# The first five of 64 samples normalised by token, and the statistics of the others stored, spread and used in other slots

### What is the reference?

```python
def _ada_ln(x, c, W_ss, b_ss):                  # layer 0, on x and on the context
    mu = jnp.mean(x, axis=-1, keepdims=True)
    var = jnp.mean((x - mu) ** 2, axis=-1, keepdims=True)
    h = (x - mu) / jnp.sqrt(var + EPS)
    ss = jax.nn.silu(c) @ W_ss + b_ss
    scale, bias = jnp.split(ss, 2, axis=-1)
    return (1.0 + scale)[:, None, :] * h + bias[:, None, :]
...
# layer 0: x = x + attend(ada_ln(x) Wq, ada_ln(ctx) Wkv) Wp              64 samples, 128 x 256 each
# layer 1: x = x + g_sa * (self attention of modulated layernorm(x))     16 heads of 16
# layer 2: x = x + cross attention(layernorm(x), ctx)
# then:    x = x + g_ff * (gelu(modulated layernorm(x) @ fc1) @ fc2)     256 -> 1024 -> 256
```

### Which lines change?

`BY_TOKEN` goes from 2 to 5, so samples 2, 3 and 4 also go by token. For samples 5 and up the statistics are turned on VectorE ahead of the residual (it was behind the normalisation), and stored by GpSimd early in the same slot 3n-4 (it was at that slot's end). They are read back to all partitions in that slot (it was 3n-3), and `x_T` and `ctx_T` are loaded at the end of slot 3n-5 (it was 3n-3).

```diff
--- before.py
+++ after.py
@@ -40,7 +40,7 @@
 STEP = 3
 PERIOD = 5
 SLOTS = STEP * (B - 1) + 18
-BY_TOKEN = 2
+BY_TOKEN = 5
 SPLIT = B - 3
 RAW = 6
 SCALE = HD ** -0.5
@@ -123,6 +123,17 @@
         return n
     n = single(19, slot)
     return n if n is not None and n < SPLIT else None
+
+
+def by_token(slots, slot):
+
+    n = single(-slots, slot)
+    return n if n is not None and 2 <= n < BY_TOKEN else None
+
+
+def use(n):
+
+    return (n - BY_TOKEN) // 2 + 1
 
 
 def inputs_ahead(slots, slot):
@@ -532,7 +543,7 @@
             def store_stats(n):
 
                 pool.wait_ge(in_st_turned, n - BY_TOKEN + 1)
-                after(pool, in_rows_loaded[n % 2], 32 * (n // 2 - 1))
+                after(pool, in_rows_loaded[n % 2], 32 * (use(n) - 1))
                 nc.gpsimd.dma_start(in_dram[n % 2].rearrange("j (k i) -> k j i", k=4), in_stT[:, :]).then_inc(in_st_stored, 16)
 
             def spread_stats(n):
@@ -547,10 +558,10 @@
             def normalize_input(n, j):
 
                 rows_n, centred, raw = in_rows[n % 2], (x_centred, c_centred)[j], (xrT[n % 2], crT[n % RAW])[j]
-                pool.wait_ge(in_rows_loaded[n % 2], 32 * (n // 2))
+                pool.wait_ge(in_rows_loaded[n % 2], 32 * use(n))
                 pool.wait_ge(t0_copied, n)
                 if j == 0:
-                    pool.wait_ge(xrT_loaded[n % 2], 16 * (n // 2))
+                    pool.wait_ge(xrT_loaded[n % 2], 16 * use(n))
                 else:
                     pool.wait_ge(crT_loaded[n % RAW], 16 * (n // RAW + 1))
                 nc.gpsimd.tensor_tensor(in_hnT[:, j, :, :], raw[:, :, :], rows_n[:, j:j + 1, :].to_broadcast([P, KT, P]),
@@ -574,24 +585,26 @@
                     move_attention(slot - 1, *task_n(slot))
                 if task_i(slot) is not None:
                     input_base(task_i(slot))
-                if inputs_ahead(3, slot) is not None:
-                    spread_stats(inputs_ahead(3, slot))
+                if inputs_ahead(4, slot) is not None:
+                    store_stats(inputs_ahead(4, slot))
                 if task_a(slot):
                     norm_step(slot, *task_a(slot))
                 if single(8, slot) is not None and single(8, slot) < BY_TOKEN:
                     load_context(single(8, slot))
-                if inputs_ahead(3, slot) is not None:
-                    load_transposed(inputs_ahead(3, slot))
-                if slot in (1, 2):
-                    input_rstd(slot)
-                if inputs_ahead(5, slot) is not None and slot > 1:
+                if slot == 1:
+                    input_rstd(1)
+                if by_token(3, slot) is not None:
+                    input_rstd(by_token(3, slot))
+                if inputs_ahead(5, slot) is not None:
                     input_rstd(inputs_ahead(5, slot))
                 if inputs_ahead(2, slot) is not None:
                     normalize_input(inputs_ahead(2, slot), 0)
+                if inputs_ahead(4, slot) is not None:
+                    spread_stats(inputs_ahead(4, slot))
                 if inputs_ahead(1, slot) is not None:
                     normalize_input(inputs_ahead(1, slot), 1)
-                if inputs_ahead(4, slot) is not None:
-                    store_stats(inputs_ahead(4, slot))
+                if inputs_ahead(5, slot) is not None:
+                    load_transposed(inputs_ahead(5, slot))
                 load_weights(slot)
 
         @block.scalar
@@ -839,6 +852,8 @@
                 if task_c(slot):
                     row_max(slot, *task_c(slot))
                     transpose_max(slot, *task_c(slot))
+                if inputs_ahead(4, slot) is not None:
+                    turn_stats(inputs_ahead(4, slot))
                 if task_a(slot):
                     residual(slot, *task_a(slot))
                 if task_b(slot):
@@ -847,12 +862,12 @@
                     normalize(slot, *task_a(slot))
                 if slot == 1:
                     input_stats(1)
-                if inputs_ahead(5, slot) is not None and slot > 1:
+                if by_token(3, slot) is not None:
+                    input_stats(by_token(3, slot))
+                if by_token(2, slot) is not None:
+                    input_normalize(by_token(2, slot))
+                if inputs_ahead(5, slot) is not None:
                     input_stats(inputs_ahead(5, slot))
-                if inputs_ahead(4, slot) is not None:
-                    if slot == 2:
-                        input_stats(2)
-                    turn_stats(inputs_ahead(4, slot))
                 if task_a(slot) and task_a(slot)[1] == 1:
                     transposed_copy(slot, task_a(slot)[0])
                 if slot == 1:
```

### What did one profiled run look like?

How to read it: one execution, slowest core, us unless ns; L and a number is a source line. 1 busy time by engine, 2 the same in 40 slices (tenths; PEclk the granted TensorE clock), 3 DMA queues, 4 the chain that set the end, 5 groups by cost and what they waited for, 6 DMA issues and landing times.

```text
span 1943.5 us, 63331 instructions
## 1 busy us (share of the span) xinstructions
PE 1835.0 (94%) x24530; PEld 1625.0 (84%) x24530; DVE 1454.9 (75%) x2522; ACT 1273.4 (66%) x2687; POOL 967.7 (50%) x1549
## 2 busy tenths in 40 slices
PE   5679999999999999999999999999999999999986
PEld 5467888888888888888888888888888888888876
DVE  3368877887877788877788878788878888887752
ACT  2246766776666677766667767766766777677652
POOL 3445545555554555554555555555545555554220
PEclk8689999999999999999999999999999999999998
DMA  6344434434434444433443434444344434443210
GB/s 214 99 132 123 120 118 121 125 119 130 124 111 125 122 123 126 130 111 118 124 127 117 134 116 121 123 130 122 119 124 124 123 121 131 125 121 120 87 50 25
DMA packets 202152, 232.06 MB, mean 119 GB/s; under 512 B 55688, under 2 KB 176456, under 8 KB 201728
## 3 DMA queue, kind: packets, MB, share of 16 engines
q1 hardware_dynamic: 174256, 164.46, 27.1%
q0 software_dynamic: 27600, 63.55, 11.6%
HBM read 93.87 MB, written 12.81 MB: 55 GB/s over the span
## 4 chain that ended last, share of the span: by engine, by line
PE 91%; DVE 3%; issue 3%; DMA 2%; ACT 1%; SPq 0%; POOL 0%; ACTq 0%; DVEq 0%
PE ps_y L947 20%; PE ps_y L1024 13%; PE ps_y L1034 12%; PE ps_x L980 11%; PE ps_y L1008 10%; PE ps_y L968 8%; PE ps_y L961 8%; PE ps_x L932 6%; PE ps_y L997 2%; DMA qp<-q 1%; DVE nm L771 1%; DVE rsum L763 1%; DMA gates_scratch<-gates 0%; PE ps_x L883 0%; POOL rstd L511 0%
## 5 line engine op out<-in xcount | busy, mean ns | idle before, releaser
L771 DVE TENSOR_REDUCE nm<-ps_x 128x16 f32<-128x2048 f32 x192 | 440.2, 2293 | 183.1 <-PE ps_x L932 183.1
L656 ACT ACTIVATE prob<-ps_x 128x1024 f32<-128x1024 f32 x384 | 372.3, 1022 | 265.7 <-PE ps_x L980 265.7
L763 DVE RECIPROCAL rsum<-o_sum 128x256 f32<-128x256 f32 x192 | 332.9, 1734 | 19.5 <-DMA o_sum<-att 19.4
L567 POOL DMA_DIRECT2D o_sum<-att x192 | 110.9, 577 | 404.8 <-ACT o_sum L666 404.8
L648 ACT ACTIVATE q<-ps_y,cols 128x128 f32<-128x128 f32 x384 | 120.2, 364 | 281.4 <-PE ps_y L947 281.4
L511 POOL TENSOR_TENSOR rstd<-ve,eps_pow 128x1 f32<-128x1 f32 x192 | 107.9, 562 | 357.0 <-DVE ve L802 356.8
L1034 PE MATMUL ps_y<-w_fc,hT 128*128 128x128 f32 x2048 | 271.4, 281 | 3.2 <-DVE v L820 1.8
L1024 PE MATMUL ps_y<-mlpT,w_fc 128*128 128x128 f32 x2048 | 262.3, 283 | 0.9 <-ACT mlpT L604 0.9
L1034 PEld LDWEIGHTS ps_y<-w_fc,hT 128*128 128x128 f32 x2048 | 242.8, 191 | 19.0 <-issue 2.7
L1024 PEld LDWEIGHTS ps_y<-mlpT,w_fc 128*128 128x128 f32 x2048 | 244.9, 196 | 9.2 <-ACT mlpT L604 1.3
L980 PEld LDWEIGHTS ps_x<-qp,kp 17*128 17x128 f32 x6144 | 191.9, 189 | 69.5 <-issue 69.5
(11 more groups left out here) (97 smaller groups left out, 3032.2 us busy)
## 6 DMA issues: line engine op xcount, KB each, us to landing
gate<-gates_scratch SPq DMA_DIRECT2D x64, 512.0 KB, 3.8
qp<-q SPq DMA_DIRECT2D x192, 128.0 KB, 2.1
kp<-k SPq DMA_DIRECT2D x192, 128.0 KB, 2.5
o_sum<-att POOLq DMA_DIRECT2D x384, 64.0 KB, 1.8
qp<-q SPq DMA_DIRECT2D x192, 112.0 KB, 2.4
kp<-k SPq DMA_DIRECT2D x192, 112.0 KB, 2.3
in_rows<-in_scratch POOLq DMA_DIRECT2D x124, 128.0 KB, 3.7
x_in<-in_x SPq DMA_DIRECT2D x64, 128.0 KB, 2.2
```

What stands on the lines that cost most here:

```text
L656: nc.scalar.activation(prob[:, :, 2 * e:2 * e + 2, :], x_of[:, :, 2 * e:2 * e + 2, :], ACT.Exp, scale=SCALE).then_inc(done[l], 1)
L763: nc.vector.reciprocal(flat(rsum[:, :, :]), o_and_sum[:, 1, :]).then_inc(sum_inverted[l], 1)
L771: nc.vector.tensor_reduce(nm[slot % 2][:, 0:H].rearrange("p (c g) -> p g c", g=G), x_of, AX.X, ALU.max, negate=True).then_inc(max_done[l], 1)
```

### How fast was the old version?

| | before |
|---|---|
| time, median of 3 (lowest to highest) | 1932.79 us (1931.33 to 1933.6) |
| the profiled execution: time, span | 1945.26 us, 1943.5 us |
| TensorE matmul busy | 1835.0 us (94%) |
| VectorE, ScalarE, GpSimd busy | 1454.9 (75%), 1273.4 (66%), 967.7 us (50%) |
| mean granted TensorE clock | 0.971 |
| TensorE busy in 200 to 1800 us | 1569.65 of 1600 us |
| TensorE busy in 40 to 160 us | 78.07 of 120 us |
| granted clock in 40:60, 60:80, 80:100 us | 0.55, 0.67, 0.67 |
| DMA of q to `qp`, 128 KB, issue to landing, median | 2.1 us |
| DMAs of `x_T`, `ctx_T`, `in_rows`, 128 KB each, the same | 3.0, 2.9, 3.7 us |

### Did it help?

The edit saved 2.4% of the run time.

| | before | after |
|---|---|---|
| time, median of 4 (lowest to highest) | 1933.19 us (1931.33 to 1945.07) | 1888.11 us (1886.36 to 1891.29) |
| the profiled execution: time, span | 1945.26 us, 1943.5 us | 1889.04 us, 1887.3 us |
| TensorE matmul busy | 1835.0 us (94%) | 1819.3 us (96%) |
| mean granted TensorE clock | 0.971 | 0.982 |
| TensorE busy, granted clock in 40 to 160 us | 78.08 us, 0.74 | 92.45 us, 0.87 |

The ratio is 0.9756 with a 95% interval from 0.9715 to 0.9797: the change takes 45 us off. So the two traces lie 56 us apart and not 45, and some of what they show in the middle is that execution's own.

The account below looks back on a forecast made before the run. TensorE was taken to set the pace in the middle, held up by others only in the first 160 us. Terms 5 + 5 - 2 + 4 = 12 us less than 1932.8 gave 1921 us, with 80% between 1909 and 1933 us.

Parts of the forecast that it names:

- The term for the first slots: At the start: gains of 5 and 5 us, less 2 us for added transposes, a gain of 8 us.
- the term for the middle: TensorE's 23.7 us of waits ahead of the scores shrink as the load burst is split; counted as 4 us.
- Slot 4 no longer waits for sample 3's statistics: 5 us: At 48 to 54 us: sample 3's statistics move to slot 6, so 5 us of TensorE's 5.59 us wait go.
- Two slow copies of q in the start get 2.5 us faster each: 5 us: At the start: q copies of 5.00 and 4.54 us lose the loads beside them, 2.5 us back from each.
- Twelve more transposes cost 2 us: Start, samples 2 to 4: twelve added transposes cost 4.1 us, about 2 us seen given holes in slots 6, 9, 12.
- A third of the 23.7 us of waiting in the middle goes, and half of that comes back: 4 us: Middle, 38 waits ahead of the scores: 8 us should go, part may come back elsewhere, so 4 us counted.
- the premise that most of the change acts in the first 160 us: Whole kernel: TensorE is held up by others only in the first 160 us, where most of the change acts.
- The strongest way to slower: loads behind the gate load of 512 KB, 24 us: Next slot's copies delayed 0.4 us for each of 59 samples: 24 us more, 1949 us; chance of slower 0.13.

### Why was the prediction wrong?

The forecast was 1921 us, 12 us less, with a range from 1909 to 1933 us. The kernel takes 1888.11 us, 45 us less. The direction was right, and so was the kind of cause: transfers that run beside the copies of q and k. What failed is how much these transfers cost. The term for the first slots was some two and a half times too small, and the term for the middle eight times.

**The main cause.** Transfers on GpSimd's queue (the statistics read back to all partitions, `x_T`, `ctx_T`, 128 KB each) ran beside SyncE's copies of q and k into the score layout, which TensorE waits for before every slot's scores. Before, this traffic stood in the slots whose number is divisible by three, slots 3m. There the second copy of q took 4.2 us with the read back beside it and 2.2 us without. k's last copy, next but one in the same queue, landed 8.2 us after the slot's reference point (the start of VectorE's reduction of the scores) and lands at 6.7 us now. From 7.8 us on, each microsecond of it is a microsecond of the slot. The change moves these transfers to slots in which they do little harm, and takes away those of samples 2 to 4. The new slots alone, with the old start, took 1902.11 us against 1936.05 us: 34 us less. Samples 2 to 4 by token, with the old slots for the others, took 1917.2 us: 19 us less. Together that is 53 us and not 45, so the two do not simply add up.

**Step by step:**

- *Slot 4 no longer waits for sample 3's statistics: 5 us.* Near in size. Before, VectorE stood 9.86 us waiting for that sample's context, and TensorE 5.59 us behind it; TensorE's wait is now 1.82 us, 3.8 us less. In the changed kernel the lead over before at slot 5 is 6.5 us, by token alone it is 6.2 us, and with the new slots alone, where the stop remains, 0.2 us. The other 2.7 us of the lead are not of this wait: k's last copy ahead of it landed that much sooner, with sample 2's transfers gone from beside it. Unused transfers put back there took 1.2 us of the lead away again.
- *Two slow copies of q in the start get 2.5 us faster each: 5 us.* The mechanism was right, the size too small. With twelve unused transfers of 128 KB put back in slots 3, 6 and 9 the kernel took 12.3 us more. The forecast counted only the two copies that lie on the chain of waits of before, and had no term for what the new slots of the later samples do in the start: they alone led by 6.8 us at slot 20. The granted clock of 40 to 160 us was 0.74 before and 0.87 after, so the same matmuls ran slower before as well.
- *Twelve more transposes cost 2 us.* The busy time of these transposes rose from 1.7 to 3.7 us (8 to 20 of them), and no wait behind them shows. A small term, of the right size at most.
- *A third of the 23.7 us of waiting in the middle goes, and half of that comes back: 4 us.* This is the step that failed. Over the same 20385 matmuls the stretch became 32.8 us shorter (between two profiled executions that lie 56 us apart, where the medians lie 45 apart). The forecast was wrong twice. First, the waits did not fall by a third but from 26.9 to 3.0 us, as nearly all of them had one cause; all but a few sat in the one slot of three that held these transfers. Second, the row of waits shows only the idle time. Another 9.0 us of busy time went with it. Nothing came back but 1.7 us in slots 3m+2. With this step falls the premise that most of the change acts in the first 160 us: of the lead of 58.8 us at slot 188, 37.4 us were won after slot 20.
- *The strongest way to slower: loads behind the gate load of 512 KB, 24 us.* It did not happen. The loads of `x_T` and `ctx_T` do take longer there (3.8 and 3.9 us, 2.9 and 2.8 before), but nothing waits for them for a slot or more. Slots 3m+2, which received the traffic, lost 1.7 us in all.

**Which of the moves counts in the middle.** With the read back alone put back into slots 3m the kernel took 15.5 us more, with the two loads alone put back 2.6 us more (inside the scatter), with both 20.8 us more, and with the turn and the store back as well 29.1 us more. These were timed on two other chips, and by the ratios to the kernel before on each chip they are 15, 0, 19 and 27 us. The difference is in the time of issue. The read back is issued within a microsecond of q's copies and delays them; the loads come 3.5 us later, when only k's last copy is under way. A page of the Trainium skill, "DMA: Bandwidth & Descriptors", section "Queues, rings and completion order", says that each DMA engine takes turns between the queues that have work for it, a packet at a time. This trace agrees with that rule as far as it shows: with work on two queues at once q's copy took about twice its time (4.2 against 2.2 us). The turns themselves were not looked at.

**Why a slow copy costs less than its delay, and more than its wait.** In slots 3m TensorE comes for the next scores 7.9 us after the slot's reference point. In all eight traces a slot 3m takes 8.62 us, or the landing of k's last copy + 0.80 us where that is more, within 0.02 us in all but two slots. That copy landed at 8.2 us before (later than 7.82 us in 45 of 53 slots), at 7.8 with only the read back put back (22 of 53), and at 6.7 in the changed kernel (5 of 53), so there are now 1.1 us to spare. Delays within the slack are free, and beyond it only the excess is paid. That is why a copy of q that was 1.8 us longer cost 15.5 us in the whole kernel and not 1.8 us in each of 59 slots (106 us). Half of that cost, by the traces, comes before slot 31.

On the other side, a stop can be followed by a loss of its own, by the clock. In the timeline of before, a stop of 1.36 us stands at 842.5 us, and matmuls behind it take nearly twice as long:

```profile
834.94 1.03 PE L968 MATMUL ps_y<-w_o,oT 128*128 128x256 f32 x4
...
842.51 0.67 PE L932 MATMUL ps_x<-kp,qp 16*128 16x128 f32 x16 [1.36 <-issue]
...
844.10 1.77 PE L947 MATMUL ps_y<-cT,w_k 128*128 128x128 f32 x8
845.66 1.91 PE L968 MATMUL ps_y<-w_o,oT 128*128 128x256 f32 x4
```

The windows view of before gives the clock there:

```profile
845.00:848.00 3.00, 3.00 (x12) 2.59 (x11) 1.11 (x3) 1.14 (x4) 0.00 (x0) 0.56 0.28 99
```

The granted clock was 0.56, mostly the lower of its two levels (1.2 and not 2.4 GHz), and this slot 3m+1 took 12.07 us, not 10.41. Four slots of the middle are like it (11.78 to 12.07 us), each right behind a slot 3m of 10.05 us or more with a stop of 1.36 to 1.86 us at its end, and the changed kernel, which has no stop of 1 us in the middle, has none. They make up the 6.4 us by which slots 3m+1 exceeded their length before. But not every such stop is followed by a fall: behind three others of before, of 1.84, 1.52 and 2.00 us (at 558, 1129 and 1159 us), the granted clock stayed at 1.00 and the next slot took 10.41 us. So the length of the stop alone does not decide it. The Trainium skill has the same kind of loss in "TensorE: Matmul & The Clock Gate", section "HAM oscillation — how this bites in real kernels": a wait for data between bursts of matmuls can send the array back to its lower clock. The page's waits are longer than these; here a stop of 1.36 us was followed by the fall and one of 2.00 us was not. What else sets it off was not tried.

**What stays open.** The share of the turn's and the store's places is 8 us by the medians, but with overlapping intervals. The split of the early 21 us is open too. The lead at slot 5 accounts for 6.5 us, and transfers put back into slots 3, 6 and 9 take away 12 to 14 us, some of it ahead of slot 5. Counted the other way, samples 2 to 4 by token give 13.8 us and the new slots 6.8 us. The added transfers came with two added waits on GpSimd, so not all of their cost need be contention.

### What carries over to other kernels?

In a pipeline that repeats, look at one period's slots apart and find the copy on which the bottleneck engine's next work hangs: how long before the engine comes for it does it land, and which transfers of other queues run beside it? A transfer that nobody waits for soon can be moved by a slot at little cost, and moving it is worth most where that copy has no slack. Compare the length of the same stretch of instructions, not the sum of its waits, since a stop can also cost clock behind it.

### What did the runs show of the hardware that was not expected?

- A copy on one queue nearly doubled in time (112 KB, 2.2 to 4.2 us in the median) beside two transfers of 128 KB on another, although the mean DMA share of the middle is only 0.41. The mean says nothing of a burst.
- Less than 0.1 us in the order of issue appears to matter. In the two kernels in which the read back was issued 0.06 us ahead of q's first copy (medians), that copy landed 6.2 and 6.3 us after the reference point; in the two in which it was issued 0.00 to 0.01 us behind, at 4.8. These kernels also differ in where the store stands, and within the first two a few slots with the same order landed at 4.8.
- A stop of 1.36 us of a TensorE that had been busy throughout was followed, within 2 us, by a stretch at a granted clock of 0.56 that cost 1.7 us more. A stop of 2.00 us in the same trace was not followed by any.
